# The square inside gelu: an activation of ScalarE or a product on GpSimd

## The diff under test

The square of gelu leaves ScalarE's program and enters GpSimd's, in the same slot: ahead of GpSimd's tasks of each step, the square of tile f-1 is made where the plan has f1 unit f, and the last one at `fl` 0. It is a product of the tile with itself where it was the activation Square. Its waits are the same (the h that last read its place in the ring, and y), and z now waits on GpSimd's semaphore.

```diff
@@ pool_program
+        def square(r, ch, f):
+            i = f % RING
+            if f >= RING:
+                eng.wait_ge(*VEC.at(("h", r, ch, f - RING)))
+            elif r + ch > 0:
+                eng.wait_ge(*VEC.at(("h", r if ch else r - 1, 1 - ch, 32 - RING + f)))
+            eng.wait_ge(*VEC.at(("y", r, ch, f)))
+            eng.tensor_tensor(gs[:, i, :], gy[:, i, :], gy[:, i, :], ALU.mult).then_inc(*POOL.up(("square", r, ch, f)))
...
         for g in range(N + 1):
+            for u in plan.fill[g] if g < N else ():
+                if u[0] == "f1" and u[3] > 0:
+                    square(u[1], u[2], u[3] - 1)
+                if u[0] == "fl" and u[3] == 0:
+                    square(u[1], u[2], 31)
             for t in plan.pool[g]:
                 task(t)
@@ scalar_program
-            eng.activation(gs[:, i, :], gy[:, i, :], AF.Square)._wait_ge(*VEC.at(("y", r, ch, f))).then_inc(*ACT.up(("square", r, ch, f)))
...
         def gelu(r, ch, slot):
-            if 1 <= slot <= 32:
-                square(r, ch, slot - 1)
             if 3 <= slot <= 34:
                 tanh(r, ch, slot - 3)
@@ vector_program
         def inner(r, ch, f):
             i = f % RING
-            eng.wait_ge(*ACT.at(("square", r, ch, f)))
+            eng.wait_ge(*POOL.at(("square", r, ch, f)))
```

## The program it belongs to

```python
xn = layernorm(x)                       # x: 32 x 2048 x 1024
attn = softmax(q k^T / 8) v @ wo.T + bo # 16 heads of 64, q, k, v from xn
# feed-forward on the 1024 of 2048 tokens with the highest router score:
h = gelu(xn[selected] @ W1 + b1)        # tanh form, F = 4096
y = sigmoid(score) * (h @ W2 + b2)
out = x + attn + (xn + scatter_add(y))
```

## Baseline

| | us |
|---|---|
| median of 3 runs | 3444.46 (3435.92 to 3822.24) |
| profiled execution, its own time | 3446.88 |
| its span on the slowest core | 3445.0 |
| TensorE matmul busy | 3135.4 (91%) |
| ScalarE busy | 2331.7 (68%) |
| VectorE busy | 1651.7 (48%) |
| GpSimd busy | 372.9 (11%) |

### Its profile

How to read it: one execution, slowest core, us unless ns; L and a number is a source line. 1 busy time by engine, 2 the same in 40 slices (tenths; PEclk the granted TensorE clock), 3 DMA queues, 4 the chain that set the end, 5 groups by cost and what they waited for, 6 DMA issues and landing times.

```text
span 3445.0 us, 95779 instructions; the slowest of 8 cores (3403.1 to 3445.0 us)
## 1 busy us (share of the span) xinstructions
PE 3135.4 (91%) x39184; PEld 1978.0 (57%) x39184; DVE 1651.7 (48%) x2901; ACT 2331.7 (68%) x2672; POOL 372.9 (11%) x377
## 2 busy tenths in 40 slices
PE   5569899899998999999998999998999999999997
PEld 3334576457655457656655556755765545765763
DVE  5566534652366662573246574266125555146122
ACT  5557667775666776786566686677566677678664
POOL 1331001000122000100012200010002100000011
PEclk9889899999999999999999999999999999999998
DMA  8887747523454533432265533343236342242258
GB/s 219 187 140 157 163 128 142 136 90 94 123 108 107 144 95 119 135 106 87 92 139 108 144 108 102 114 132 103 87 102 120 69 119 77 76 108 69 68 111 135
DMA packets 205649, 401.50 MB, mean 117 GB/s; under 512 B 90672, under 2 KB 94960, under 8 KB 195056
## 3 DMA queue, kind: packets, MB, share of 16 engines
q1 hardware_dynamic: 183328, 306.18, 29.4%
q0 software_dynamic: 21904, 89.21, 16.6%
HBM read 300.06 MB, written 146.64 MB: 130 GB/s over the span
## 4 chain that ended last, share of the span: by engine, by line
PE 76%; DVE 12%; DMA 6%; issue 3%; ACT 2%; SPq 1%; POOL 0%; POOLq 0%; DVEq 0%; ACTq 0%
PE ps_f L850 14%; PE ps_s L865 13%; PE ps_v L881 12%; PE ps_f L790 11%; PE ps_f L841 11%; PE ps_f L801 7%; PE ps_f L833 6%; PE ps_t L812 1%; DVE junk L1061 1%; DVE h_sb L1082 1%; DVE gs L1087 1%; DVE junk L1060 1%; ACT attn L911 1%; DVE gy L1097 1%; DMA tok<-xnd 1%
## 5 line engine op out<-in xcount | busy, mean ns | idle before, releaser
L911 ACT ACTIVATE attn<-ps_s 128x1024 bf16<-128x1024 f32 x2048 | 1981.9, 1024 | 982.6 <-PE ps_s L865 982.4
L881 PEld LDWEIGHTS ps_v<-v_sb,attn 128*128 128x128 bf16 x16384 | 629.1, 98 | 245.5 <-issue 122.2
L881 PE MATMUL ps_v<-v_sb,attn 128*128 128x65 bf16 x16384 | 681.4, 195 | 86.4 <-DVE ostg L1174 73.8
L865 PE MATMUL ps_s<-q_sb,k_sb 64*128 64x512 bf16 x4096 | 643.7, 388 | 41.9 <-ACT attn L911 39.7
L850 PEld LDWEIGHTS ps_f<-w_sb,h_sb 128*128 128x128 bf16 x8192 | 465.2, 99 | 107.5 <-issue 107.3
L850 PE MATMUL ps_f<-w_sb,h_sb 128*128 128x128 bf16 x8192 | 506.9, 221 | 6.0 <-DVE h_sb L1082 5.5
L790 PE MATMUL ps_f<-xn_T,wq_sb 128*128 128x512 bf16 x1984 | 483.7, 388 | 28.4 <-DVE gy L1097 12.6
L841 PE MATMUL ps_f<-xng_T,w_sb 128*128 128x512 bf16 x2048 | 491.3, 384 | 13.0 <-DMA w_sb<-w1d 6.4
L790 PEld LDWEIGHTS ps_f<-xn_T,wq_sb 128*128 128x128 bf16 x1984 | 177.3, 99 | 315.5 <-issue 145.2
L841 PEld LDWEIGHTS ps_f<-xng_T,w_sb 128*128 128x128 bf16 x2048 | 182.1, 98 | 303.0 <-issue 122.3
L1165 DVE TENSOR_TENSOR y_sb<-ps_f,b_sb 128x512 f32<-128x512 f32 x64 | 44.3, 692 | 529.7 <-PE ps_f L850 529.7
(11 more groups left out here) (96 smaller groups left out, 1794.4 us busy)
## 6 DMA issues: line engine op xcount, KB each, us to landing
w_sb<-w1d SPq DMA_DIRECT2D x256, 256.0 KB, 3.0
w_sb<-w2d SPq DMA_DIRECT2D x64, 1024.0 KB, 5.3
out<-ost POOLq DMA_DIRECT2D x64, 512.0 KB, 6.2
xst<-x SPq DMA_DIRECT2D x48, 512.0 KB, 5.2
out<-xst SPq DMA_DIRECT2D x48, 512.0 KB, 4.3
wq_sb<-wqkvd SPq DMA_DIRECT2D x92, 256.0 KB, 3.3
tok<-od SPq DMA_DIRECT2D x64, 256.0 KB, 3.7
od<-ostg SPq DMA_DIRECT2D x126, 128.0 KB, 3.4
```

The costliest lines, as they stand in the source:

```text
L865: mm = eng.matmul(ps_s[i][:, par * 512:(par + 1) * 512], k_sb[64 * par:64 * par + 64, p % 2, kt * 128:(kt + 1) * 128], q_sb[64 * par:64 * ...
L881: mm = eng.matmul(ps_v[:, par, q * 65:(q + 1) * 65], attn[:, g % 2, i, par, q * 128:(q + 1) * 128], v_sb[:, p % 2, kt, par, 0:65], start=( ...
L911: eng.activation(attn[:, g % 2, i].rearrange("p a q -> p (a q)"), ps_s[i][:, :], AF.Exp, scale=0.125)._wait_ge(*SCORE.at((g, i))).then_inc ...
```

## A guess before measuring

TensorE was taken to bound the kernel where the change acts. From 3444 us, plus 45 for layernorm coincidences, plus 8 for half-row ends, less 10 for ScalarE's relief: about 3485 us, 3432 to 3570 in 8 of 10 cases.

## Measured

Slower: a run takes 1.4% more time than it did.

The changed kernel takes 1.0141 times the time of before, 95% interval 1.0121 to 1.0161: 3486.12 to 3490.94 us a run, against 3435.92 to 3444.46 us.

A forecast was written before the change was run, and what follows sets the result against it.

The forecast's parts named there:

- What bounds the stretch: First feed-forward product: TensorE bounds the kernel there, with tiles in consecutive slots leaving its bank 2.86 us apart.
- ScalarE's relief: 256 squares, 162.7 us, leave ScalarE; gain at most TensorE's 39.7 us wait for exponentials, counted as 10 us.
- The square on GpSimd: GpSimd's two-input product over 512 columns, estimated at 0.9 to 1.3 us from its one-input pass of 1.19 us.
- The hold: GpSimd and VectorE seem to lock each other out where VectorE reads two tiles; square starts behind z, then delays h.
- a VectorE slot of 3.2 us: Where two such tiles follow each other, VectorE's slot becomes 3.2 us against 2.86; projections between them leave time to catch up.
- The layernorm term: Where a tile's layernorm (about 5 us of VectorE) comes on top: 1.5 to 2 us TensorE wait, some 25 times, 45 us.
- The ends of the half rows: At the end of each of the eight half rows, 1 us was added, 8 us in the sum.
- The dependency of z on GpSimd: The square is due two slots later, so GpSimd's latency was called covered.

The follow-up runs named there:

- spare products: Kernel before, squares still on ScalarE, plus 256 GpSimd products of a constant tile with itself that nobody waits for, released by the same y: ratio 1.0130 (1.0101 to 1.0159).

## Afterwards

### Why the prediction was right, and which of its terms were off

The main cause of the outcome is a hold between GpSimd and VectorE. While GpSimd makes a square, an operation of VectorE with two SBUF inputs (h, z), and also the last pass of the layernorm with one, waits for its end, and the other way round. The change made VectorE 98.1 us busier with the same instructions (1651.7 to 1749.8 us) and the kernel 1.4% longer: 3486 to 3491 us, where 3485 was forecast. The mechanism was forecast; that the number came so close is in part luck, as the terms below show. They add up to 3487 us, which the forecast rounded.

- **What bounds the stretch, and what ScalarE's relief is worth.** The forecast said that TensorE sets the pace, 2.86 us from one f1 tile to the next, and that taking 162.7 us of squares off ScalarE would bring at most a part of the 39.7 us for which TensorE waited for it; it counted 10 us. With the squares left out on both engines the kernel took 0.9999 times the time of before (0.9982 to 1.0015), and that wait was still 40.4 us. The direction of the argument held; the 10 us were too many. The measured value is nil, or 6 us at most by the interval. With spare products on GpSimd, leaving the squares out brought the ratio from 1.0130 to 1.0106, with intervals that overlap, so that a small gain beside a held VectorE is not ruled out.
- **The square on GpSimd.** The forecast estimated 0.9 to 1.3 us from a one-input pass; the shortest took 1.03 us, the median 1.48 us with the hold in it. By the Trainium skill, "GPSIMD Engine Reference", section 3.1, an f32 product with two inputs takes about 2.6 cycles per element at 1.2 GHz, 1.11 us for 512 as an estimate; the trace's 1.03 us is a little below that.
- **The hold.** It was inferred from two rows of before, a GpSimd pass of 1.61 us instead of 1.19 beside h and a z of 0.78 us instead of 0.69. The 1.61 us was no exception: the 48 passes of that kind took 1.51 us in the median, 1.19 us at least. The hold was shown in three ways. Products of a constant tile that nobody waits for, with the squares back on ScalarE, put h at 240.7 us (179.7 before) and the kernel at 1.0130. Two memsets in place of each product, as long in sum but reading nothing, left h at 179.6 us and the kernel at 0.9995. And in the timeline an operation that meets a square ends a fixed time behind it, 0.55 us for 87 of the 90 held h, and a square that starts beside a z ends 0.90 us behind that z in the median. By the Trainium skill, "SBUF — State Buffer", section "Who interferes with whom", a VectorE instruction with two SBUF inputs contends with a GpSimd instruction that reads SBUF, not with one that only writes, and the loser fully blocks. By that rule, the trace agrees, with these 240.7 and 179.6 us.
- **How often it strikes.** The forecast had a VectorE slot of 3.2 us where two f1 tiles follow each other, with projections between them to catch up. 90 of 256 h were held, 81 of them directly behind z, while the median h stayed at 693 ns: where something else lies between z and the next h, the square mostly passes unseen.
- **How much reaches TensorE.** The forecast put the loss into some 25 coincidences with a layernorm, 45 us. The plan has 26 such layernorm tiles, so the count was right. The price was not: with spare products only in the steps of a layernorm (69 of 256) the stretches with f1 units took 31.0 us more, 24.7 of them away from the ends of the half rows, 0.95 us a tile where 1.8 was counted. With the other 187 alone they took 18.0 us more, 12.6 away from the ends, which the forecast counted as free. In the last row, with no layernorm beside it, the two half rows of the changed kernel still lost 3.7 and 0.8 us. The layernorm term was too large and a term for the rest was missing. These sums can be off by some 7 us: a kernel that took 0.9999 times the time of before showed that much.
- **The ends of the half rows.** 1 us each was counted, 8 us, and it was somewhat more. TensorE's wait for h ahead of the second product did not grow (5.5 and 5.1 us). But its waits for exponentials there went from 16.3 to 22.3 us, mean of eight cores, as tanh stands ahead of them and waits for a late z; the steps around the eight ends took 195.1 us before and 206.9 us after, 11.8 us more.
- **Why the sum was close.** The f1 stretches grew by 46.9 us: 11.8 us at the ends and 35.1 us elsewhere, where the forecast had 8 and 45 us. The 10 us too many there and the 10 us of relief that never came cancelled.
- **The dependency of z on GpSimd** was called covered. Products awaited by nobody, with the square left out, gave 1.0106 against the change's 1.0141, with intervals that overlap: by the middle values a fourth of the loss. z waited 12.9 us in all for squares. "Covered" is nearly right; how much remains is open.

### What to carry to other kernels

Before an elementwise operation goes to GpSimd, look at what VectorE does in the moment that releases it. Where that was an operation with two SBUF inputs, the two ran one after the other here, and the bill went to VectorE, even though its busy share was 48%: where it also had the layernorm, it lost 0.60 us to each 1.03 us product, and 0.45 us came out as kernel time. Relief for an engine is worth no more than the wait that ends on it; a kernel that leaves the work out altogether (here 0.9999) shows that ceiling by itself.

### What the runs showed of the hardware that was not expected

- A hold shows nowhere as a wait. The trace puts it into the duration: squares of 1.03 us recorded with 1.48 (the median), h of 0.69 us with 1.41. The distance between a group's minimum and its mean is a sign, but not proof: three squares that queued up behind each other, 1.00 us from start to start, were recorded with 1.63 us each.
- It strikes small operations too. An operation on a single column with two inputs (128 x 1), 0.22 us before, took 0.88 us behind a square; the 48 of them took 13.0 us more in sum than before:

```profile
1474.96 0.88 DVE L1009 SCALAR_TENSOR_TENSOR rt<-r,ve 128x1 f32<-128x1 f32 x1
```

- A memset of 128 x 512 f32 on GpSimd took 524 ns and held neither h nor z, but the one-input layernorm pass of VectorE, which does 1,024 columns in 0.81 us (a 512-column pass from a bank took 0.75 us), was up to 1071 ns long in that kernel, where it had taken 815 ns at most. The Trainium skill, "SBUF — State Buffer", section "Who interferes with whom", has VectorE's two-port modes contend with GpSimd, without the condition that GpSimd reads; the 1071 ns agree.
- When three squares stood in a row, having waited behind scatters on GpSimd, a z that began while they ran (from 1450.95 to 1454.57) came through only after the last of them, 0.56 us behind its end. A waiting VectorE was not let in between two squares that time:

```profile
1450.95 3.62 POOL L751 TENSOR_TENSOR gs<-gy 128x512 f32<-128x512 f32 x3
...
1452.70 2.43 DVE L1091 SCALAR_TENSOR_TENSOR gs<-gs,gy 128x512 f32<-128x512 f32 x1 [1.12 <-POOL gs L751]
```
